# Cross-attention and expert FFN: activations stored by token tile, tile stores moved behind an expert tile, half of the next x's statistics moved into the softmax phase

## What was changed

Three things change. The DRAM copy of the activations is laid out by token tile, so that the load of a tile reads 16 x 128 floats in one run for each partition, and the store of a batch is cut at the tile borders into two or three transfers; the loops over the middle batches on SyncE and GpSimd are unrolled for that. ScalarE's store of a finished FFN tile moves, in the tiles that have expert tiles, behind the first of them. And VectorE takes four of the eight statistics of the next x before the low parts of the exponentials, and two, not four, after each of the value tiles 4 and 5.

```diff
-    xT_d = nc.dram_tensor("xT_scratch", [P, KD, T], F32).ap()
+    xT_d = nc.dram_tensor("xT_scratch", [P, TT, KD, P], F32).ap()
...
+        def pieces_of(b):
+
+            first, last = b * LQ, (b + 1) * LQ
+            return [(t, max(first - t * P, 0), min(last - t * P, P))
+                    for t in range(first // P, -(-last // P))]
+
+        def xT_count(batches):
+            return 16 * sum(len(pieces_of(b)) for b in range(batches))
...
             def store_xT(b):
                 sp.wait_ge(xT_staged, (b + 1) * NX)
-                sp.dma_start(xT_d[:, :, bass.ds(b * LQ, LQ)], xT_st[:, :, :]).then_inc(xT_stored, 16)
+                for t, lo, hi in pieces_of(b):
+                    sp.dma_start(xT_d[:, t, :, lo:hi], xT_st[:, :, t * P + lo - b * LQ:t * P + hi - b * LQ]
+                                 ).then_inc(xT_stored, 16)
...
-                sp.dma_start(a_in[A_SLOT[v]][:, :, :], xT_d[:, :, t * P:(t + 1) * P]).then_inc(a_loaded[A_SLOT[v]], 16)
+                sp.dma_start(a_in[A_SLOT[v]][:, :, :], xT_d[:, t, :, :]).then_inc(a_loaded[A_SLOT[v]], 16)
...
-            with sp.Fori(1, NB - 1) as b:
+            for b in range(1, NB - 1):
                 one(b, "mid")
...
                 if g < PAIRED:
                     if g > 1:
                         tile_high(g + 1, range(KD // AQ) if g in ROUTING else (0, 1))
-                    store_tile(g - 1)
+                    if g not in Y_TILES:
+                        store_tile(g - 1)
...
                     rows_out(s)
                     if s + 2 < SL:
                         expert_high(s + 2)
+                    if s == Y_TILES[g][0]:
+                        store_tile(g - 1)
...
                 if old:
                     x2T_low(NX - 1)
+                if new:
+                    dve.wait_ge(xn_loaded, b * 16 + 16)
+                    for i in range(4):
+                        stats(xn, st1, stat1, i)
                 for q in range(NQ):
...
                     if new and e in (4, 5):
-                        if e == 4:
-                            dve.wait_ge(xn_loaded, b * 16 + 16)
-                        for i in range(4 * (e - 4), 4 * (e - 4) + 4):
+                        for i in range(2 * e - 4, 2 * e - 2):
                             stats(xn, st1, stat1, i)
...
-            with pool.Fori(1, NB - 1) as b:
+            for b in range(1, NB - 1):
                 reciprocal_root(ve2, rs2, var2, rstd2, b - 1)
                 stage_xT("mid", b, b - 1)
```

More of the change, by code:

```diff
@@ L532, in one @@
                         load_w(j)
-                    sp.wait_ge(xT_stored, (NB - 2) * 16)
+                    sp.wait_ge(xT_stored, xT_count(NB - 2))
                     load_a(0)
@@ L647, in _ @@
             sp.wait_ge(val_used, NB * CH * NT)
-            sp.wait_ge(xT_stored, (NB - 1) * 16)
+            sp.wait_ge(xT_stored, xT_count(NB - 1))
             for g in range(GT):
@@ L666, in _ @@
                     sp.wait_ge(x2_stored, NB * 32)
-                    sp.wait_ge(xT_stored, NB * 16)
+                    sp.wait_ge(xT_stored, xT_count(NB))
                     sp.wait_ge(hn_stored, NB * 16)
@@ L1577, in stage_xT @@
             def stage_xT(stage, b, of):
-                if not (isinstance(of, int) and of == 0):
-                    at_least(pool, xT_stored, of * 16)
+                if of > 0:
+                    pool.wait_ge(xT_stored, xT_count(of))
                 for n in range(NX):
@@ L1615, in entry_ids @@
             def entry_ids():
-                pool.wait_ge(xT_stored, NB * 16)
+                pool.wait_ge(xT_stored, xT_count(NB))
                 ids = count_i[:, 0:2 * TT].rearrange("p (i t) -> p i t", i=2)
```

## The program it belongs to

```python
def _L0_xattn_ref(query, key):
    a = jnp.einsum('bqd,bkd->bqk', query, key)
    e = jax.nn.softmax(a, axis=-1)
    return jnp.einsum('bqk,bkd->bqd', e, key)

def _L0_ffn_ref(x, base_w, base_b, A, B, router_w):
    base_out = jnp.einsum('bsi,oi->bso', x, base_w) + base_b
    res_hidden = jnp.einsum('bsi,ri->bsr', x, A)
    probs = softmax(jnp.einsum('bsi,ei->bse', x, router_w))
    topw, topi = jax.lax.top_k(probs, 2)
    topw = topw / (jnp.sum(topw, axis=-1, keepdims=True) + 1e-06)
    combine = jnp.sum(one_hot(topi, 16) * topw[..., None], axis=-2)
    delta = jnp.einsum('bse,bsr,eor->bso', combine, res_hidden, B)
    return base_out + delta * 0.5

x = x + _L0_xattn_ref(_layernorm(x), ctx)      # x (8, 224, 2048), ctx (8, 750, 2048), float32
x = x + _L0_ffn_ref(_layernorm(x), base_w, base_b, A, B, router_w)   # 16 experts, rank 64
```

## The kernel as it stood

| | us |
|---|---|
| median of 3 runs (1430.12 to 1438.4) | 1431.38 |
| profiled execution's own time | 1436.82 |
| its span | 1433.4 |
| TensorE busy | 1361.7 (95%) |
| VectorE busy | 935.2 (65%) |
| ScalarE busy | 623.8 (44%) |
| GpSimd busy | 320.4 (22%) |
| TensorE busy in the first 60 us | 41.51 |
| a_in, 37 loads of 1024 KB, issue to landing, median | 7.8 |
| xT_scratch, 8 stores of 1792 KB, the same | 11.8 |

### Its profile

One profiled execution on the slowest core, in us unless ns is written; L12 is line 12 of the kernel. 1 busy time (PEld: TensorE's weight loads), 2 busy tenths in 40 slices (PEclk: granted clock), 3 DMA queues, 4 the chain that ended last, 5 costly groups with the idle time before them and its releaser, 6 DMA issues.

```text
span 1433.4 us, 18364 instructions
## 1 busy us (share of the span) xinstructions
PE 1361.7 (95%) x6777; PEld 1106.7 (77%) x6777; DVE 935.2 (65%) x1179; ACT 623.8 (44%) x777; POOL 320.4 (22%) x247
## 2 busy tenths in 40 slices
PE   5999999999999999999999999989989999999998
PEld 4778787787878778786888777767777888888886
DVE  5576777778677777768565476766767744644553
ACT  3355554535564554555421366765766400101000
POOL 2002002020201102020614733544444011111110
PEclk9999999999999999999999999999999999999999
DMA  8968678587867858669757697999995998788783
GB/s 287 293 204 271 197 249 257 199 250 246 267 202 249 262 194 249 229 226 239 206 163 185 181 301 216 297 315 280 290 299 119 337 269 257 242 245 255 241 242 125
DMA packets 206520, 345.34 MB, mean 241 GB/s; under 512 B 26912, under 2 KB 119072, under 8 KB 196768
## 3 DMA queue, kind: packets, MB, share of 16 engines
q1 hardware_dynamic: 187872, 277.06, 64.3%
q0 software_dynamic: 10528, 52.85, 12.1%
q10 hardware_dynamic: 8064, 14.68, 2.9%
HBM read 260.87 MB, written 99.41 MB: 251 GB/s over the span
## 4 chain that ended last, share of the span: by engine, by line
PE 35%; DMA 11%; DVE 3%; issue 2%; ACT 2%; POOL 1%; SPq 0%; ACTq 0%; POOLq 0%; DVEq 0%
PE scores L849 11%; PE scores L850 11%; PE scores L851 11%; DMA res<-x_scratch 5%; DMA y_scratch<-y_out,yrow_i 5%; PE work L885 1%; DMA w_in<-in_wT_dram 1%; PE work L886 1%; ACT b_hl L1069 1%; ACT y_out L1077 1%; DVE a_l L1419 1%; DVE raw_l L1176 1%; DMA hs_scratch<-hg,pos_i 0%; DVE w_l L1410 0%; DVE b_hl L1462 0%
## 5 line engine op out<-in xcount | busy, mean ns | idle before, releaser
L849 PE MATMUL scores<-w_h,a_h 128*128 128x512 f32 x896 | 353.4, 394 | 3.0 <-issue 3.0
L851 PE MATMUL scores<-w_h,a_l 128*128 128x512 f32 x896 | 351.9, 393 | 0.0
L850 PE MATMUL scores<-w_l,a_h 128*128 128x512 f32 x896 | 351.9, 393 | 0.0
L1053 ACT ACTIVATE a_h<-a_in 128x512 fp32r<-128x512 f32 x148 | 83.8, 622 | 320.5 <-DMA a_in<-xT_scratch 223.7
L849 PEld LDWEIGHTS scores<-w_h,a_h 128*128 128x128 f32 x896 | 169.6, 189 | 40.8 <-issue 3.4
L851 PEld LDWEIGHTS scores<-w_h,a_l 128*128 128x128 f32 x896 | 169.3, 189 | 38.1
L850 PEld LDWEIGHTS scores<-w_l,a_h 128*128 128x128 f32 x896 | 169.5, 189 | 37.2
L1176 DVE TENSOR_TENSOR raw_l<-raw_in,val_h 128x512 fp32r<-128x512 f32 x192 | 154.9, 827 | 43.8 <-ACT val_h L979 43.5
L715 PE MATMUL scores<-ctxT_h,nT_h 128*112 128x494 f32 (+1 forms) x512 | 174.8, 342 | 6.9 <-DVE x L1212 3.3
L1419 DVE TENSOR_TENSOR a_l<-a_in,a_h 128x512 fp32r<-128x512 f32 x148 | 110.5, 794 | 103.8 <-ACT a_h L1053 100.2
L717 PE MATMUL scores<-ctxT_h,nT_l 128*112 128x494 f32 (+1 forms) x512 | 171.6, 335 | 0.0
(11 more groups left out here) (149 smaller groups left out, 1979.2 us busy)
## 6 DMA issues: line engine op xcount, KB each, us to landing
ctxT_in<-in_ctxT_dram SPq DMA_DIRECT2D x64, 750.0 KB, 7.3
raw_in<-in_ctx_dram SPq DMA_DIRECT2D x32, 1280.0 KB
a_in<-xT_scratch SPq DMA_DIRECT2D x37, 1024.0 KB, 7.8
w_in<-in_wT_dram SPq DMA_DIRECT2D x32, 512.0 KB, 9.3
x<-in_x_dram SPq DMA_DIRECT2D x8, 1792.0 KB, 10.1
xT_scratch<-xT_st SPq DMA_DIRECT2D x8, 1792.0 KB, 11.8
res<-x_scratch SPq DMA_DIRECT2D x56, 256.0 KB, 7.4
y_add<-y_scratch SPq DMA_DIRECT2D x56, 256.0 KB, 5.6
```

Of the source, the lines that this page charges most:

```text
L849: pe.matmul(o, ah, wh, start=(k == 0), stop=False)
L850: pe.matmul(o, ah, wl, start=False, stop=False)
L851: last = pe.matmul(o, al, wh, start=False, stop=(k == KD - 1))
```

## Measured

Run time went down by 1.6%.

| | before | after |
|---|---|---|
| median | 1436.4 us (6 runs, 1430.12 to 1440.86) | 1414.11 us (6 runs, 1410.08 to 1418.09) |
| span of the profiled execution | 1433.4 us | 1409.8 us |

The kernel is 1.6% faster: the ratio of the times is 0.9842, with a 95% interval of 0.9819 to 0.9866.

A forecast was written before the change was run, and what follows sets the result against it. TensorE, working 1361.7 of the 1433.4 us span, was taken to set the time. Expert pauses 12 + clock 3 + attention 4 - stores 2 = 17 us, so 1414 us, between 1404 and 1426 us 8 times in 10.

The forecast's parts named there:

- would land sooner: Expert stage: a_in read in 8 KB runs lets res, queued behind it, land sooner, with GpSimd's scatter and VectorE's part.
- the expert term: Expert stage: 12 us back from fewer pauses of TensorE and 3 us from its granted clock.
- 3 us from its clock: Expert stage, granted clock 0.95 over 224 us: half speed costs about 11 us, of which fewer pauses return 3.
- The pause term: Expert stage: 12 of the 18.7 us that TensorE waits for copies of y_out come back.
- ScalarE would copy y_out earlier: Expert stage: the tile store moves behind the first expert tile, so ScalarE copies earlier; within the 12 us, not sized separately.
- the attention term: Attention: fewer statistics before the first low parts shorten TensorE's raw_l wait, about 0.6 us in each of seven batches, 4 us.
- the early statistics fit VectorE's pause: Attention: the four early statistics fit the pause of VectorE while ScalarE copies the exponentials; no size of its own.
- 2 us of loss: Attention: cut batch stores with shorter runs lose 1 to 2 us; unrolled loops cost nothing on the path.
- The danger named in the prediction: Attention: late next x and slower stores cost 3 us in each of seven batches, nothing won in expert stage: 1452 us.

## Review

### Why the forecast time was near, and two of its terms were not

The prediction said 1414 us and 17 us of gain; measured were 1414.1 us and 22.3 us (1436.4 to 1414.1, ratio 0.9842). The kernel before took 1436.4 us over six runs and not the 1431.4 us of the first three, which is why the time is right and the gain 5 us larger. That the time was met to 0.1 us is luck: the kernel before was taken 5 us too fast, and the errors of the terms, told below, offset one another in part.

**The main cause.** Two parts make the gain, and alone they come to 13.9 and 9.2 us in the medians, together about the whole 22.3 us. The larger is the load of a_in, the FFN's activations read back from DRAM, in runs of 8 KB instead of 512 B. With the layout by token tile alone the kernel took 1425.6 us where the kernel before took 1439.5 us (ratio 0.9893, 0.9845 to 0.9941); with the whole change but a padding of 16 floats behind every block of 128, which makes the runs 512 B again, it took 1429.0 us against 1439.3 us (0.9925), where the whole change has 0.9842. So the length of the runs is worth 0.8% to 1.1% of the time, 12 to 15 us. The smaller part is that four of the next x's eight statistics are taken before the low parts of the exponentials: alone this gave 1430.3 us against 1439.5 us (0.994, 0.9915 to 0.9965). Moving ScalarE's stores of finished tiles gave nothing measurable (0.9987, 0.996 to 1.0013).

**How the short runs cost time.** The prediction said that res, a tile's residual rows, queued behind a_in, would land sooner, and with it GpSimd's part. That step was right where it mattered. Between the 12th and the 27th tile the slowest load of a_in landed 21.1 us after its issue before and 11.8 us after the change, and the slowest res 21.2 and 15.4 us; GpSimd's wait for res fell from 85.0 to 50.1 us, and was 87.8 us with the whole change in 512 B runs. (The median res took longer, 12.8 us where it had taken 8.0 us: the gain is in the longest landings, for which GpSimd waits.) SyncE's issue of res itself took up to 13.6 us behind a_in, and at most 1.3 us afterwards. The harm is not tied to res: with res issued ahead of a_in, the load of hs, the experts' hidden rows, stood 15.72 us at its issue, TensorE waited 19.0 us for hs, ScalarE 40.8 us for a_in, and the kernel was not faster (1.0011, 0.9976 to 1.0046). The Trainium skill, page "DMA: Bandwidth & Descriptors", section "Queues, rings and completion order", says that on each DMA engine the descriptors are consumed in ring order. By that rule res is begun only behind all the pieces of a_in ahead of it; the trace before agrees, where a slow a_in landed at 933.5 us and the res behind it at 934.2 us. The same page, section "Specifications", puts the least transfer for line rate at 512 B. This case's runs were exactly that long, and the a_in loads of the expert stage landed in 11.1 us at the median against 8.6 us with 8 KB runs. The measurement decides: at 512 B there was still 12 us of the kernel to win.

**The size of the expert term.** The prediction had 12 us from fewer pauses of TensorE and 3 us from its clock. In the two profiles the stage shrank by 12.1 us, of which the pauses gave 5.3 us (22.5 to 17.3 us idle) and busy time 6.9 us (the same 1099 matmuls, 260.75 to 253.89 us, at 0.95 and 0.98). The pause term was too large: the prediction counted 12 of 18.7 us of waits for y_out as won; between the 12th and the 27th tile they went from 19.5 to 13.3 us, 12.5 us of them for ScalarE, behind the landing of scattered rows, for which ScalarE now waits 48.8 us. Other profiles bear out the pauses and not the 6.9 us. TensorE was idle in this stage for 17.1 and 17.5 us in two more kernels with 8 KB runs (the layout alone, and with the stores moved too), and for 23.4 and 26.3 us in two more with 512 B runs (the stores moved alone, and the whole change padded). But its busy time was 258.9 and 258.3 us in the first two and 256.0 us in both of the others, so 8 KB runs did not shorten it as such. That the pauses and the busy time of the two profiles together came near the sum of 15 us is luck.

**ScalarE's stores.** The prediction said that with the store of the finished tile moved behind the first expert tile, ScalarE would copy y_out earlier. It did stop waiting for VectorE (20.9 us before, none after), but alone the move left TensorE's pauses at y_out at 18.6 us, with 16.6 us before: ScalarE then stood 63.8 us for GpSimd's scatters of earlier rows to land, where it had stood 41.3 us. This step was wrong; the wait in front of the late one was removed, and the late one was the scatter.

**The size of the attention term.** The prediction had 0.6 us per batch, 4 us in all, from a shorter wait of TensorE for raw_l, the low part of the values. Measured were 1.9 us in each of six middle periods, 11.2 us together, and 486.4 us for the six with the statistics alone where 497.5 us stood before, so they come from the statistics. The term was mis-sized: both waits for raw_l in a batch vanish, 0.85 and 0.56 us, not a part of one; the second stood 7.8 us later, when ScalarE's value copies came late after its two normalisations of the next x, which wait for all eight statistics and now start 17.5 us after the row maxima instead of 19.6 us. The rest of the 1.9 us, some 0.5 us per period, is in no wait, but in the starts of the matmuls around the two pauses (start and duration, us, in the kernel before):

```profile
319.44 0.39 PE L820 MATMUL scores<-val_h,eT_l 110*112 110x512 f32 x1
320.67 0.49 PE L818 MATMUL scores<-val_h,eT_h 128*112 128x512 f32 x1 [0.85 <-DVE raw_l L1176]
321.00 0.39 PE L819 MATMUL scores<-raw_l,eT_h 128*112 128x512 f32 x1
```

Without a pause these matmuls overlap: they start 0.23 us apart, though each is recorded as 0.39 us long. Round this pause the starts are 1.23 and 0.33 us apart, 1.10 us more than two undisturbed steps, of which the profile books 0.85 us as waiting; round the second they are 0.96 and 0.32 us apart, 0.82 us more. The two make the 1.9 us. A short pause of TensorE so cost here about 0.26 us more than the wait that is booked. That the early statistics fit VectorE's pause was right in the middle batches: they end at 388.8 us, and the low part starts at 388.95 us, 6.4 us behind the row maxima as before.

**What was charged against it.** The cut stores and the unrolled loops cost nothing in a middle batch: with the layout alone, which has both, its period is 82.9 us, as before, where the prediction had put 2 us of loss. The danger named in the prediction, early statistics that wait for the next x and hold up the exponentials, was real in one batch: in the first, TensorE waited 6.8 us for eT_l, in place of 1.7 us for eT_l and 2.7 us for raw_l. The load of the next x is issued 12.9 us ahead of the row maxima there (40.65 and 53.57 us); in a middle batch it is 17.4 us (365.16 and 382.56 us), and no such wait appears.

**What stays open.** Where the last of the 12 to 15 us lies: the expert stage took 271.2 to 275.9 us in three profiles with 8 KB runs and 279.4 to 286.9 us in four with 512 B runs and the old order in the queue, some 9 us apart on average, and the eleven tiles before it are 1 to 2 us apart. How much of the loss is the longer landing of a_in and how much SyncE's standing at the next issue wasn't separated, nor why only four of eleven issues stood so long; moving res alone shows that the order within the queue doesn't cure it.

### What to carry to other kernels

When an intermediate goes to DRAM and is read back many times, lay it out as the reads want it, in one run per partition: here the 8 writes got shorter runs and the 37 reads long ones, and the writes cost nothing that could be seen. Look for the price of short runs at the slowest loads and at the transfer behind them in the same queue, not at the median load: here the median landing differed by 2.5 us and the slowest by 9.3 us. And before an instruction is moved to shorten an engine's wait, look at the next wait behind it: if that one is a transfer, the time only changes its name.

### What was not expected of the hardware

- A transfer in many pieces can hold up SyncE at the issue of the one behind it. The load of res, 256 KB, took 0.33 us at the median to issue in front of a_in (9.5 us at the longest), and 0.44 us behind a_in in long runs, but 12.94 us behind one a_in in 2048 pieces of 512 B, and 11.3 to 13.6 us behind four of eleven such loads (2.0 to 3.8 us behind the others); the issue of those pieces itself took only 0.55 us. The four are those whose own landing was slow, 17.8 to 21.1 us.
- A pause of 0.85 us in a row of overlapping matmuls made them 1.10 us later, and one of 0.56 us made them 0.82 us later.
- The same expert-stage program differed by about 4 us between executions (283.3 and 286.9 us with the old layout and order, 271.2 and 275.8 us with the new ones). In the second pair the busy time of the 1099 matmuls was 253.9 and 258.3 us, at granted clocks of 0.98 and 0.97, and their idle time nearly the same (17.3 and 17.5 us).
